# Running the counting pass and layer 0's dense work as one loop in a four-layer graph network

## The edit

The counting pass and the dense work of layer 0 become one loop: 17 turns, each with six counting groups and one superblock. Eight superblocks and two groups are left; the groups follow the loop, and the superblocks come last, with the store and inversion of the counts put between the first of them. The counting one-hots move to the gathered rows' buffer and have two banks, so that a group's windows are added after the next group's one-hots are made; ScalarE stages the destinations and relations for counting. In layer 0, ScalarE alone copies products into the staging buffer. The weights and indices are loaded from ScalarE's queue, GpSimd fills the counts' buffer with zeros, and the four copies of later sums are zeroed by SyncE's queue once the first gather pass has ended.

```diff
+SPAN = 6
+STAGES = 3
...
+    mixed = min(max(ngroups - 2, 0) // SPAN, nsb)
+    left = nsb - mixed
+
+    def early_total(reps):
+
+        return reps * mixed + left
...
-        hot_b = flat(tab_s).bitcast(BF16)[:, 0:GROUP * P].rearrange("p (u n) -> p u n", u=GROUP)
+        hot_b = flat(rows).bitcast(BF16).rearrange("p (b u n) -> p b u n", b=2, u=GROUP)
...
+        def counting(e, reps, before, dense, group, after):
+
+            with e.Fori(0, reps) as r:
+                before(r)
+                if mixed:
+                    with e.Fori(0, mixed) as i:
+                        f = e.snap(r * mixed + i)
+                        for u in range(SPAN):
+                            if group is not None:
+                                group(r, i * SPAN + u, u, True)
+                            dense(f, i, u)
+                for u in range(ngroups - SPAN * mixed):
+                    if group is not None:
+                        group(r, SPAN * mixed + u, u, False)
+                after(r)
...
-            sp.wait_ge(add_done, quads_before(reps, 1) + 4)
-            settle(sp)
-            sp.dma_start(counts_dram, counts).then_inc(counts_out, 16)
-            sp.wait_ge(counts_out, 16)
-            sp.dma_start(wide, over_all(counts_dram)).then_inc(wide_in, 16)
...
+            chain = {0: store_counts, 2: store_parts, 3: load_inverses}
+            for t in range(left):
+                load_x(reps * mixed + t, mixed + t)
+                if t in chain:
+                    chain[t]()
...
+                    sp.wait_ge(add_done, quads_before(reps, 2) + 4)
+                    for agg in agg_dram:
+                        sp.dma_start(agg[0:nsb * 4 * P].rearrange("(r p) c -> p r c", p=P),
+                                     zeros[:, :].unsqueeze(1).broadcast_to([P, nsb * 4, P])).then_inc(zeroed, 16)
...
+            pool.memset(scratch[:, 0:nacc], 0.0).then_inc(filled, 1)
...
-            for c, (agg, s) in enumerate(zip(agg_dram, scattered)):
-                blocks = nsb * 4 + (c >= LANES)
-                pool.dma_start(agg[0:blocks * P].rearrange("(r p) c -> p r c", p=P),
-                               zeros[:, :].unsqueeze(1).broadcast_to([P, blocks, P])).then_inc(s, 16)
-                if c < LANES:
-                    pool.dma_start(agg[blocks * P:(blocks + 1) * P], zeros[:]).then_inc(tab_out[c], 16)
+            for agg, s, given in zip(agg_dram, scattered, tab_out + e_out):
+                pool.dma_start(agg[nsb * SB:nsb * SB + P // 2], zeros[0:P // 2, :]).then_inc(given, 16)
+                pool.dma_start(agg[nsb * SB + P // 2:nsb * SB + P], zeros[0:P // 2, :]).then_inc(s, 16)
...
+                def store_early(f, at):
+
                     for j in range(4):
-                        if not is_wide(p) and j < 3:
-                            continue
-                        done = (j + 1) * len(cuts(p))
-                        pool.wait_ge(evac_a, i * (n_chunks(p) // 2) + (2 + chunks(k) // 2 + (done + 1) // 2))
-                        pool.wait_ge(evac_v, i * (n_chunks(p) // 2) + (2 + chunks(k) // 2 + done // 2))
-                        if is_wide(p):
-                            pool.dma_start(table[:, bass.ds(i, 1), j, :].rearrange("p s w -> p (s w)"),
-                                           staged(p, j, 0, width)).then_inc(tab_out[lane(p, j)], 16)
-                        else:
-                            pool.dma_start(table[:, bass.ds(i, 1), :, :].rearrange("p s j w -> p (s j) w"),
-                                           flat(tab_s)[:, 0:4 * width].rearrange("p (j w) -> p j w", j=4)
-                                           ).then_inc(tab_out[0], 16)
-
-                wait_stores(pool, k)
+                        pool.wait_ge(e_evac, f * e_chunks + ((j + 1) * len(e_cuts) + 4))
+                        settle(pool)
+                        pool.dma_start(table[:, bass.ds(at, 1), j, :].rearrange("p s w -> p (s w)"),
+                                       tab_s[:, j % LANES, 0:width]).then_inc(e_out[j % LANES], 16)
...
+            for dst, name in ([(src_i, "src"), (dst_i, "dst"), (first_i, "first")] + [(W[n], n) for n, _ in WEIGHTS]
+                              + [(wfilt1, "wfilt1"), (cols, "cols")] + [(bias_row[n], n) for n in ROWS]):
+                act.dma_start(dst[:], d[name]).then_inc(loaded, 16)
...
+            def count_stage(r, g, bank):
+
+                act.wait_ge(c_hot, (r * ngroups + g) * 4 + 4)
+                settle(act)
+                part = bass.ds(g * GROUP, GROUP)
+                act.activation(rw_c[:, bank, 0, :], rel_dst[:, part], ACT.Copy)
+                act.activation(rw_c[:, bank, 1, :], etype[:, part], ACT.Copy).then_inc(c_staged, 1)
+
+            def early_sd(f):
+
+                act.wait_ge(e_var, f + 1)
+                settle(act)
+                act.activation(nrm[:, :, 1], nrm[:, :, 0], ACT.Sqrt).then_inc(e_sd, 1)
+
+            def early_h(f):
+
+                act.wait_ge(e_nrm, f + 1)
+                act.wait_ge(e_hT_mm, f + 1)
+                settle(act)
+                for j in range(4):
+                    a = act.activation(h[:, j, :], xn[:, j, :], ACT.Relu, bias=nrm[:, j, 3:4], scale=nrm[:, j, 2:3])
+                a.then_inc(e_h, 1)
+
+            def early_hT(f):
+
+                act.wait_ge(e_hT_mm, f + 2)
+                act.wait_ge(e_mm, f * e_chunks + 1)
+                settle(act)
+                act.activation(hT_s[:], ps[1][:], ACT.Copy).then_inc(e_hT, 1)
+
+            def early_root(f, at):
+
+                act.wait_ge(e_root, f + 1)
+                settle(act)
+                act.activation(acc[:, bass.ds(at * SB, SB)], ps[2][:], ACT.Identity, bias=col[DENSE[0]["bias"]]
+                               ).then_inc(e_init, 1)
+
+            def early_chunks(f, cs):
+
+                for c in cs:
+                    j, (a, b) = c // len(e_cuts), e_cuts[c % len(e_cuts)]
+                    act.wait_ge(e_mm, f * e_chunks + (c + 2))
+                    act.wait_ge(e_out[j % LANES], f * 32 + 16 * (j // LANES + 1))
+                    settle(act)
+                    act.activation(tab_s[:, j % LANES, a:b], ps[3 + c % 4][:, 0:b - a], ACT.Copy).then_inc(e_evac, 1)
+
+            def early_part(f, at, u):
+
+                if u == 0:
+                    early_sd(f)
+                elif u == 1:
+                    early_h(f)
+                elif u == 2:
+                    early_hT(f)
+                else:
+                    if u == 3:
+                        early_root(f, at)
+                    early_chunks(f, range((u - 3) * e_chunks // 3, (u - 2) * e_chunks // 3))
+
+            def count_start(r):
+
+                act.wait_ge(win_step, r * 3 + 3)
+                settle(act)
+                for g in range(min(2, ngroups)):
+                    count_stage(r, g, g % STAGES)
+
+            def count_ahead(r, g, u, looped):
+
+                if looped or u + 2 < ngroups - SPAN * mixed:
+                    count_stage(r, g + 2, (u + 2) % STAGES)
+
+            act.wait_ge(type_out, 16 * n_attr)
+            counting(act, reps, count_start, early_part, count_ahead, lambda r: None)
...
+            def count_products(r, g, u, looped):
+
+                turn = pe.snap(r * ngroups + g)
+                bank = u % 2
+                pe.wait_ge(c_rel, turn + 1)
+                pe.wait_ge(c_add, turn * 4 + 4)
+                for q in range(4):
+                    pe.wait_ge(c_hot, turn * 4 + (q + 4 * STAGES + 1))
+                    for v in range(QUAD * q, QUAD * (q + 1)):
+                        mm = pe.matmul(ps[7 * bank][0:NCNT, q * P:(q + 1) * P], rel_hot[:, bank, v, :], hot_b[:, bank, v, :],
+                                       start=v % QUAD == 0, stop=v % QUAD == QUAD - 1)
+                mm.then_inc(c_mm, 1)
+
+            def early_transposes(f):
+
+                pe.wait_ge(e_h, f + 2)
+                pe.wait_ge(e_hT, f + 1)
+                for j in range(4):
+                    mm = pe.matmul(ps[1][:, j * P:(j + 1) * P], h[:, j, :], ident[:], start=True, stop=True)
+                mm.then_inc(e_hT_mm, 1)
+
+            def early_root(f):
+
+                pe.wait_ge(e_hT, f + 2)
+                pe.wait_ge(e_init, f + 1)
+                pe.matmul(ps[2][:], W[DENSE[0]["root"]][:], hT_s[:], start=True, stop=True).then_inc(e_root, 1)
+
+            def early_products(f, cs):
+
+                for c in cs:
+                    j, (a, b) = c // len(e_cuts), e_cuts[c % len(e_cuts)]
+                    pe.wait_ge(e_evac, f * e_chunks + (c + 1))
+                    pe.matmul(ps[3 + c % 4][:, 0:b - a], hT_s[:, j * P:(j + 1) * P], W[DENSE[0]["table"]][:, a:b],
+                              start=True, stop=True).then_inc(e_mm, 1)
+
+            def early_part(f, at, u):
+
+                if u == 1:
+                    early_transposes(f)
+                if u == 2:
+                    early_root(f)
+                if 2 <= u < 5:
```

(270 more changed lines are left out.)

86 lines of the change are left out of this document (36 added, 50 removed).

## The program it belongs to

```python
h = jnp.maximum(_layernorm(x), 0.0)                       # 12500 x 128
seg = dst * 10 + edge_type                                # edge_type = argmax of 10 attributes
sums = segment_sum(h[src], seg)                           # per destination and relation
cnt  = segment_sum(ones, seg)
mean = (sums / maximum(cnt, 1)).reshape(N, 10, -1)
h1 = relu(einsum('nrd,rdo->no', mean, w_rel) + h @ root + bias)   # then a second such layer on h1
```

## The kernel as it stood

| what | before |
|---|---|
| time, median of 3 | 16266.34 us (16259.64 to 16266.36) |
| profiled execution | 16280.69 us, span 16279.0 us |
| PE / VectorE / ScalarE / GpSimd busy over the span | 51% / 42% / 19% / 66% |
| zeros for the sums in DRAM | 4 stores by GpSimd's queue, at the start |
| clock granted to PE over the span | 0.592 of full |

### Its profile

The page is one execution under the profiler, slowest core; times in us unless marked ns, Lnnn a source line. Parts: engine busy times, 40 slices in busy tenths (PEclk is TensorE's granted clock), DMA queues, the critical chain, the costliest instruction groups (busy, mean ns, idle before and its releaser), DMA issues.

```text
span 16279.0 us, 179436 instructions
## 1 busy us (share of the span) xinstructions
PE 8337.2 (51%) x36107; PEld 6623.5 (41%) x36108; DVE 6834.9 (42%) x28429; ACT 3055.8 (19%) x6469; POOL 10780.9 (66%) x10307
## 2 busy tenths in 40 slices
PE   2374444474444444444544444444444777777777
PEld 1144444433333333333433333333333555555555
DVE  7642222245555533333333333355554344444442
ACT  0043323220000010000200000100000444444443
POOL 0027777737777657777477777577775488888882
PEclk6585555585555565555655555555555677777775
DMA  3053333341121231112211121333333466666665
GB/s 98 9 205 105 105 104 104 99 170 52 52 52 52 72 89 52 52 52 52 71 52 52 52 52 52 83 103 103 103 103 82 95 118 119 118 119 117 118 118 122
DMA packets 1043036, 1436.88 MB, mean 88 GB/s; under 512 B 208285, under 2 KB 644148, under 8 KB 1042956
## 3 DMA queue, kind: packets, MB, share of 16 engines
q0 software_dynamic: 552016, 851.84, 24.3%
q1 hardware_dynamic: 490984, 584.65, 12.3%
HBM read 1101.27 MB, written 334.40 MB: 88 GB/s over the span
## 4 chain that ended last, share of the span: by engine, by line
POOL 24%; issue 12%; DMA 10%; PE 3%; ACT 1%; DVE 0%; POOLq 0%; ACTq 0%; SPq 0%; DVEq 0%
POOL scratch L633 10%; DMA agg_dram<-acc,sum_row 9%; POOL rows L633 9%; POOL agg_dram L619 5%; PE ps L967 1%; PE ps L968 1%; DMA table_dram<-tab_s 0%; PE ps L986 0%; PE ps L998 0%; PE ps L1010 0%; ACT hT_s L661 0%; ACT yT L730 0%; DVE yT L1358 0%; ACT hT_s L659 0%; PE ps L1005 0%
## 5 line engine op out<-in xcount | busy, mean ns | idle before, releaser
L633 POOL DMA_INDIRECT rows<-table_dram,row_st x4160 | 3965.6, 953 | 1329.6 <-issue 1266.1
L633 POOL DMA_INDIRECT scratch<-table_dram,row_st x4160 | 3969.3, 954 | 1267.6 <-issue 1267.6
L840 PE MATMUL ps<-tab_s,rows 128*128 128x128 f32 x8320 | 2112.8, 435 | 3066.8 <-DMA rows<-table_dram,row_st 2914.0
L840 PE MATMUL ps<-scratch 128*128 128x128 f32 x8320 | 2112.0, 435 | 3025.6 <-DMA scratch<-table_dram,row_st 2975.4
L840 PEld LDWEIGHTS ps<-tab_s,rows 128*128 128x128 f32 x8320 | 1831.9, 324 | 3343.8 <-issue 1849.2
L840 PEld LDWEIGHTS ps<-scratch 128*128 128x128 f32 x8320 | 1831.0, 324 | 3302.7 <-issue 1965.5
L1171 DVE TENSOR_TENSOR acc<-ps,acc 128x128 f32 x2080 | 608.1, 292 | 6022.4 <-PE ps L840 5817.1
L619 POOL DMA_INDIRECT agg_dram<-acc,sum_row x1664 | 2643.8, 1589 | 531.3 <-issue 384.9
L692 ACT ACTIVATE row_st<-row_i 128x16 int32 (+1 forms) x520 | 112.2, 216 | 9188.0 <-PE ps L840 9142.5
L1215 DVE TENSOR_SCALAR scratch<-ps,rw_st 128x128 f32<-128x128 f32 x3328 | 1093.6, 403 | 77.0 <-DVE etype L1240 39.7
L1215 DVE TENSOR_SCALAR tab_s<-ps,rw_st 128x128 f32<-128x128 f32 x3328 | 1093.6, 402 | 21.4 <-DVE etype L1240 17.2
(11 more groups left out here) (193 smaller groups left out, 11080.4 us busy)
## 6 DMA issues: line engine op xcount, KB each, us to landing
scratch<-in_src_row SPq DMA_DIRECT2D x832, 256.0 KB, 3.5
table_dram<-tab_s POOLq DMA_DIRECT2D x200, 640.0 KB, 3.2
scratch<-type_dram SPq DMA_DIRECT2D x416, 256.0 KB, 3.4
scratch<-in_dst_row SPq DMA_DIRECT2D x416, 256.0 KB
rows<-table_dram,row_st POOLq DMA_INDIRECT x4160, 2.5
scratch<-table_dram,row_st POOLq DMA_INDIRECT x4160, 2.5
scratch<-table_dram SPq DMA_DIRECT2D x416, 64.0 KB
agg_dram<-acc,sum_row POOLq DMA_INDIRECT x1664, 4.0
```

The source lines that it names most:

```text
L633: pool.indirect_dma_start(row_banks[bank][:, u, :], None, table_dram[p["rels"]], bass.IndirectOffsetOnAxis(ap=row_st[:, bank, u:u + 1], ax ...
L840: mm = pe.matmul(ps[bank][:, q * P:(q + 1) * P], rows[:, u, :], hot[:, u, :], start=u % QUAD == 0, stop=u % QUAD == QUAD - 1)
```

## Expected

Stages before the first gathers run in series, VectorE pacing counting and TensorE 92% busy in the dense stage. Terms -206 - 45 - 18 + 45 + 8 + 30 = -186 give 16,080 us, between 15,985 and 16,180.

## Timing with the edit

Run time went down by 1.7%.

The kernel takes 15,987.66 us (median of 8 runs, 15,978.27 to 15,991.9) beside 16,267.07 us before (8 runs): a ratio of 0.9827 with a 95% interval of 0.9817 to 0.9838, or 279 us less. The profiled execution has a span of 15,984.7 us, 294.3 us shorter than the profiled one of before. By the two traces the first gather starts 359.6 us earlier, the second dense stage is 51.5 us longer, and the stages behind it lose 14 us in small differences. (The profiled execution of the kernel before was 14 us above its median, so the traces differ by 294 us and the medians by 279.) Each of the first five gather passes keeps its length within 2 us.

The account below looks back on a forecast made before the run.

Parts of the forecast that it names:

- Counting and dense work side by side: Dense stage of layer 0: seventeen superblocks at 12.1 us each move under counting, so 206 us leave the path.
- The pace of the joint loop: Counting joined with dense work: 38 us a turn, 17 turns and two groups about 656 us, 45 more than counting alone.
- TensorE at half clock would stall VectorE: Joint loop: at half clock a superblock's products take twice 9.2 us, plus 14 us counting; bunched parts, two banks, 38 us.
- a slower end: Half clock stays, VectorE stalls to 47 us a turn, zeros delay stores 100 us: near 16,305 us; chance of slower 0.03.
- The inverses and ScalarE's copies: Behind counting: inverses run beside the eight superblocks left, 45 us saved; losing VectorE's half of the copies costs about 8 us.
- The prologue: Before counting: without the zeros' DMA traffic and the attribute loads' cost to VectorE, 18 us come off.
- The zeros beside the second dense stage: Second dense stage: zeros meet a stage whose twin already takes 0.61 of the DMA engines; about 30 us lost.

## Review

### Why the prediction came out in the right direction and too small

The measured 15,987.7 us lies within the range of 15,985 to 16,180 us, at its very edge; the forecast was 186 us less and the result 279 us less. The main cause of the result is that the first gather starts 359.6 us earlier (1135.1 to 775.5 us). About 180 us of this come from running the counting pass and the dense work of 17 superblocks side by side in one loop (the joint loop), 147 us from counting's new form (two banks, the adds one group later, destinations and relations staged by ScalarE), in which VectorE hardly waits, 29 us from the prologue and 4 us from the inverses. The zeros take back 51.5 us later.

- **Counting and dense work side by side (predicted: 206 us leave the path).** With counting in its new form but all the superblocks behind it, the first gather came at 955.6 us and the time was 0.9935 of before; together they give 775.5 us and 0.9827. So running them together is worth 180 us at the first gather: the superblocks that moved took 220 us with them, and the joint loop pays 40 us for their norms and whatever else they cost VectorE there (counting stretch 502.6 beside 462.8 us).
- **The pace of the joint loop (predicted: 38 us for six groups and a superblock, 45 us more than counting alone had taken). This is the term that failed.** It measured about 29 us a turn ((621.6 - 116.6 - 8.6) / 17, from the loop's first instruction at 116.6 us to the last add's end at 621.6, less two groups of 4.3 us), and the whole stretch took 505 us where 656 were predicted. The prediction let VectorE lose time to its register loads and wait for TensorE. The loads are still in the program, now behind a group's one-hots, but no idle time shows there, and no add waited for TensorE. Counting alone in the new form takes 462.8 us instead of 610.1, a group 4.37 us instead of 5.87, at the same half clock of TensorE. By the timelines the waits for TensorE (0.22 and 0.57 us a group), the idle issue of 0.79 us and the copies of destinations and relations, 0.32 us, are gone from VectorE. With the adds put back behind their own group, and the two banks kept, VectorE waits 101 us for TensorE, the first gather comes 109 us later, and the time rises to 0.9895 of before. So adding one group later carries most of what the prediction missed in the joint loop, 108 of 151 us (the stretch took 610.9 us without it). How the rest divides between the copies that ScalarE took over and the place of the register loads wasn't tried.
- **TensorE at half clock would stall VectorE (the reason for 38 us, and part of the way to a slower end).** It did not: no add waited for TensorE, which was about 75% busy, and the granted clock in the joint loop moved between its two levels, 0.50 and 1.00 (1.2 and 2.4 GHz; in one turn 1.00 from 304 to 320 us and 0.50 from 322 to 330), with means of 0.73 to 0.85 in the windows. The faster clock may be a part of this. By an estimate from the traces, a superblock's products at half clock (twice 9.2 us) and six groups' counting (14 us) make 32 us of TensorE's work, more than the turn of 29 us; no run had the joint loop at half clock throughout. The clock alone was not enough: with the adds behind their own group it was 0.71 to 0.74, and they waited.
- **The inverses and ScalarE's copies (predicted: 45 us saved, 8 lost).** The sum was too high. From the last add to the first gather it takes 154.2 us with eight superblocks left; the same sum (379.6 before, less the 206 us moved) allows 173.6, so about 19 us are won and not 37. With all 25 superblocks behind counting the same stretch is 376.1 us beside 379.6, a gain of 3.5 us. The trace after shows TensorE stopping twice in that stretch for ScalarE's copies into the staging buffer, 6.21 and 10.23 us, while the counts and inverses move. The slower copying is worth about 6 us for eight superblocks, by an estimate from the pace in full flow (34 matmuls each, 265 in 100 us beside 281), so it is the 45 us that were too high, and the two stops are near the size of what is missing. How the loss divides wasn't tried.
- **The prologue (predicted: 18 us).** The first instruction of counting comes 28.5 us earlier (145.1 to 116.6 us). The zeros' traffic was most of the reason: with the zeros back at the start VectorE waits for data again and ends its prologue at 137.0 us and not at 115.9, and the first one-hot, which then also waits for the nodes, comes at 158.3 us instead of 118.7.
- **The zeros beside the second dense stage (predicted: 30 us lost).** It cost 51.5 us (305.0 to 356.5). With the zeros stored five groups into the next gather pass the stage took 303.4 us, the pass stayed at 2088.8 us, and the time fell to 0.979 of before. The zeros and the table's stores were issued by different engines, yet had the DMA engines full at 1.00 and 328 GB/s. The Trainium skill says of this, in "DMA: Bandwidth & Descriptors", section "Issuing engines are not separate DMA queues", that transfers from any issuing engine run on the same 16 DMA engines and interleave. The trace agrees: although another queue holds the zeros, ScalarE's copies waited 130 us for the table's stores to land, and 60 us with the zeros elsewhere.

By the traces the terms are -28.5 for the prologue, -106 for the counting stretch, -225 behind it and +51.5 for the zeros, -308 in all; 14 us of it are lost in later stages that weren't tried, most of them behind the fifth gather pass. Predicted were -18, +45, -243 and +30. So it is partly luck that the time lies inside the range: the counting stretch alone was missed by 151 us, and the errors in the inverses, the zeros and the later stages went the other way.

### What to carry to other kernels

An engine that sets a loop's pace should not be asked in the same turn for the result of what it has just handed on: consuming one turn later, with a second bank, took the waits away and left room for other work on the engine that was waited for. When two stages are joined, work out the turn from what the pacing engine itself has to do, and add other engines' time only where a wait for them would still stand. Bulk stores that are needed late were best put here into a stage with DMA share to spare (0.19 to 0.20 without them) and not into one at 0.6.

### What was not expected of the hardware

The gathers of one row a partition kept their pace, 80 in 100 us, with the DMA engines 97% busy by bulk stores of another queue, while the dense stage, with its two 640 KB stores in turn, lost 51 us to the same stores. And while TensorE had the counting matmuls alone, it was granted 0.50 of its clock throughout (120 to 500 us with the superblocks behind the counting); in the joint loop, with the dense products between them, the windows show 0.73 to 0.85: the added work came with a faster clock on the engine that it was added to.
